# Masked attention on one core: the mask added by sixteen 32x32 pieces of the TensorE array, once for two steps

### What does this kernel compute?

```python
q, k, v = (einsum('nd,hdk->hnk', h, W) for W in (Wqs, Wks, Wvs))     # 8 heads of 64
scores = einsum('hqk,hmk->hqm', q, k) * 64 ** -0.5
scores = scores + 0.01 * eye - 1e16 * (1.0 - adj)
att = softmax(scores, axis=-1)
x = x + einsum('hqm,hmk,hko->qo', att, v, Wo)
```

### What was edited?

The low query parts stay in quarters of 64x64, now for both steps of a burst one after the other. Then the mask is added for both steps together by sixteen matmuls of 32x32: piece (r, u) takes 32 partitions of the mask, r, and writes 32 partitions of the scores, u; r also says which of the two steps and which half of its buffer. The mask tile is stored for that in four groups of 32 partitions, and the key tiles of the steps are numbered by `key_tile`. Each block's mask comes in 16 transfers of 32 partitions (the first block's in 32, in two parts) where there were 8 of 64 partitions. The shared waits on the mask move with it.

```diff
--- before.py
+++ after.py
@@ -1564,14 +1564,18 @@
     CA = 640
     OB = 2
     NOB = QS // OB
-    MC = 2
-    MJ = NJ // MC
+    R = 4
+    B32 = P // R
+    NQ = NT // R
+    QC = NQ * P
+    FIRST = [(0, NQ // 2), (NQ // 2, NQ)]
+    WHOLE = [(0, NQ)]
     ITEM_INC = 16 * 7
-    MASK_INC = 16 * 4
-    assert S % BURST == 0 and LAG % BURST == 0 and LAG < NJ
+    MASK_INC = 16 * R * R
+    assert BURST == 2 and R == 2 * BURST and NJ == NQ * BURST and S % BURST == 0 and LAG % BURST == 0 and LAG < NJ
     with ExitStack() as ctx:
         s = Scope(nc, ctx, "at")
-        mask = s.sb("mask", [P, 2, 2, QS, HC], F16)
+        mask = s.sb("mask", [P, 2, R, QS, QC], F16)
         ks = s.sb("ks", [P, 2, N], F16)
         kd = s.sb("kd", [P, 2, HC], F16)
         v = s.sb("v", [P, 2, NT * VC], F16)
@@ -1589,7 +1593,8 @@
         psS = s.ps("psS", [P, SLOTS, 2 * QB])
         psO = s.ps("psO", [P, NOB, 512])
 
-        mask_in = [[s.sem(f"mask_in{k}{m}") for m in range(MC)] for k in range(2)]
+        first_mask_in = [s.sem(f"first_mask_in{m}") for m in range(len(FIRST))]
+        mask_in = [s.sem(f"mask_in{k}") for k in range(2)]
         item_in = [s.sem(f"item_in{k}") for k in range(2)]
         v_in = [s.sem(f"v_in{k}") for k in range(2)]
         scored = s.sem("scored")
@@ -1640,13 +1645,13 @@
             for b in range(NB):
                 if b > 1:
                     pool.wait_ge(scored, (b - 1) * H * NJ)
-                for m in range(MC):
-                    cols = slice(m * MJ * P, (m + 1) * MJ * P)
-                    for r in range(2):
-                        for u in range(2):
-                            pool.dma_start(mask[r * dh:(r + 1) * dh, b % 2, u, :, cols],
-                                           maskD[b * QS:(b + 1) * QS, u * dh:(u + 1) * dh, r * HC + m * MJ * P:r * HC + (m + 1) * MJ * P]
-                                           .rearrange("q p n -> p q n")).then_inc(mask_in[b % 2][m], 16)
+                for m, (n0, n1) in enumerate(WHOLE if b else FIRST):
+                    for r in range(R):
+                        group = slice(r * B32, (r + 1) * B32)
+                        for u in range(R):
+                            pool.dma_start(mask[group, b % 2, u, :, n0 * P:n1 * P],
+                                           maskD[b * QS:(b + 1) * QS, u * B32:(u + 1) * B32, r * QC + n0 * P:r * QC + n1 * P]
+                                           .rearrange("q p n -> p q n")).then_inc(mask_in[b % 2] if b else first_mask_in[m], 16)
             spread_bad(nc, pool, bad, bad_ready, bad_spread)
 
         def place(g):
@@ -1655,33 +1660,46 @@
 
         @block.tensor
         def _(pe):
-            def score_quarters(g):
+            def key_tile(j, half):
+                return half * NJ + (j % BURST) * NQ + j // BURST
+
+            def score_low(g):
                 it, j, k = place(g)
-                b = it // H
                 if g >= SLOTS:
                     pe.wait_ge(exp_done, g - SLOTS + 1)
                 if j == 0:
                     pe.wait_ge(item_in[k], (it // 2 + 1) * ITEM_INC)
-                if j % MJ == 0 and it % H == 0:
-                    pe.wait_ge(mask_in[b % 2][j // MJ], (b // 2 + 1) * MASK_INC)
+                kt = key_tile(j, 0)
                 for u in range(2):
                     to = slice(u * dh, (u + 1) * dh)
-                    keys = slice(j * P + u * dh, j * P + (u + 1) * dh)
-                    for r, of in enumerate((ks, kd)):
-                        rows = slice(r * dh, (r + 1) * dh)
-                        nc.tensor.matmul(psS[to, g % SLOTS, r * QB:(r + 1) * QB], of[rows, k, keys], qb[rows, k, :],
+                    keys = slice(kt * P + u * dh, kt * P + (u + 1) * dh)
+                    for half, of in enumerate((ks, kd)):
+                        rows = slice(half * dh, (half + 1) * dh)
+                        nc.tensor.matmul(psS[to, g % SLOTS, half * QB:(half + 1) * QB], of[rows, k, keys], qb[rows, k, :],
                                          start=True, stop=False, skip_group_check=True)
-                for u in range(2):
-                    to = slice(u * dh, (u + 1) * dh)
-                    for r in range(2):
-                        rows = slice(r * dh, (r + 1) * dh)
-                        nc.tensor.matmul(psS[to, g % SLOTS, r * QB:(r + 1) * QB].rearrange("p (q n) -> p q n", n=P), c.mask_ident[rows, rows],
-                                         mask[rows, b % 2, u, :, j * P:(j + 1) * P], start=False, stop=False, skip_group_check=True)
+
+            def add_mask(g):
+                it, j, k = place(g)
+                b, n = it // H, j // BURST
+                if it % H == 0:
+                    if b == 0 and n in (0, NQ // 2):
+                        pe.wait_ge(first_mask_in[n // (NQ // 2)], MASK_INC)
+                    if b > 0 and n == 0:
+                        pe.wait_ge(mask_in[b % 2], (b + 1) // 2 * MASK_INC if b % 2 else b // 2 * MASK_INC)
+                tiles = [(r, u, slice(r * B32, (r + 1) * B32), slice(u * B32, (u + 1) * B32)) for u in range(R) for r in range(R)]
+
+                def scores(r, to):
+                    half, x = divmod(r, BURST)
+                    return psS[to, (g + x) % SLOTS, half * QB:(half + 1) * QB]
+
+                for r, u, rows, to in tiles:
+                    nc.tensor.matmul(scores(r, to).rearrange("p (q n) -> p q n", n=P), c.mask_ident[rows, rows],
+                                     mask[rows, b % 2, u, :, n * P:(n + 1) * P], start=False, stop=False, skip_group_check=True)
 
             def score_whole(g):
                 it, j, k = place(g)
                 for r in range(2):
-                    kt = r * NJ + j
+                    kt = key_tile(j, r)
                     mm = nc.tensor.matmul(psS[:, g % SLOTS, r * QB:(r + 1) * QB], ks[:, k, kt * P:(kt + 1) * P], qa[:, k, :],
                                           start=False, stop=True, skip_group_check=True)
                 mm.then_inc(scored, 1)
@@ -1706,7 +1724,9 @@
 
             for g in range(0, S + LAG, BURST):
                 for x in range(g, min(g + BURST, S)):
-                    score_quarters(x)
+                    score_low(x)
+                if g < S:
+                    add_mask(g)
                 for x in range(g, min(g + BURST, S)):
                     score_whole(x)
                 for x in range(max(0, g - LAG), g - LAG + BURST):
```

### What does the profiler show before the change?

One profiled execution on the slowest core, in us unless ns is written; L12 is line 12 of the kernel. 1 busy time (PEld: TensorE's weight loads), 2 busy tenths in 40 slices (PEclk: granted clock), 3 DMA queues, 4 the chain that ended last, 5 costly groups with the idle time before them and its releaser, 6 DMA issues. The chain is left out here.

```text
span 2848.5 us, 80313 instructions
## 1 busy us (share of the span) xinstructions
PE 2690.3 (94%) x33712; PEld 1787.7 (63%) x33712; DVE 2172.3 (76%) x3226; ACT 1963.6 (69%) x2552; POOL 64.2 (2%) x105
## 2 busy tenths in 40 slices
PE   5969999996999699999999999999999999999989
PEld 2548888884444256666666666666666666666644
DVE  5566777763333289999999999999999999999954
ACT  3632222223333289999999999999999999999931
POOL 0000000002000100000000000000000000000000
PEclk9989999997999899999999999999999999999999
DMA  4046666655332483463463464464464464434354
GB/s 136 0 157 246 251 257 250 250 214 168 122 107 93 124 201 106 109 161 99 117 160 97 115 154 107 103 160 114 102 158 116 102 155 118 101 98 111 88 209 151
DMA packets 155162, 404.86 MB, mean 142 GB/s; under 512 B 49056, under 2 KB 90016, under 8 KB 130272
## 3 DMA queue, kind: packets, MB, share of 16 engines
q1 hardware_dynamic: 141824, 352.97, 41.2%
q0 software_dynamic: 13024, 47.45, 7.0%
HBM read 316.41 MB, written 83.95 MB: 141 GB/s over the span
## 5 line engine op out<-in xcount | busy, mean ns | idle before, releaser
L1748 DVE TENSOR_TENSOR at_plo<-at_e,at_phi 128x1024 f16<-128x1024 f32 x1024 | 1254.7, 1225 | 109.9 <-ACT at_phi L1724 80.4
L1721 ACT ACTIVATE at_e<-at_psS 128x1024 f32<-128x1024 f32 x1024 | 1062.0, 1037 | 116.1 <-PE at_psS L1685 115.6
L1701 PE MATMUL at_psO<-at_v,at_phi 128*128 128x129 f16 x8192 | 785.2, 221 | 1.4 <-issue 0.8
L1703 PE MATMUL at_psO<-at_v,at_plo 128*128 128x65 f16 x8192 | 771.6, 193 | 0.8 <-issue 0.7
L1701 PEld LDWEIGHTS at_psO<-at_v,at_phi 128*128 128x128 f16 x8192 | 727.0, 97 | 70.7 <-issue 16.8
L1703 PEld LDWEIGHTS at_psO<-at_v,at_plo 128*128 128x128 f16 x8192 | 721.5, 98 | 54.7 <-issue 1.9
L1724 ACT ACTIVATE at_phi<-at_psS 128x640 f16<-128x640 f32 x1024 | 739.0, 722 | 0.0
L1685 PE MATMUL at_psS<-at_qa,at_ks 128*128 128x512 f16 x2048 | 531.8, 382 | 0.0
L595 PE MATMUL ga_psO<-l_emx,ga_colsT 128*128 128x260 f16 x4096 | 460.6, 273 | 1.4 <-DVE ga_colsT L643 1.4
L1672 PE MATMUL at_psS<-at_qb,at_ks 64*64 64x512 f16 x2048 | 405.6, 389 | 30.6 <-DMA at_kd<-k_high 28.6
L595 PEld LDWEIGHTS ga_psO<-l_emx,ga_colsT 128*128 128x128 bf16 x4096 | 394.7, 97 | 60.3 <-issue 1.7
(11 more groups left out here) (117 smaller groups left out, 1433.4 us busy)
## 6 DMA issues: line engine op xcount, KB each, us to landing
at_v<-v_parts SPq DMA_DIRECT2D x64, 1032.0 KB, 5.5
ga_rows<-in_adj SPq DMA_DIRECT2D x32, 2048.0 KB, 7.7
mask_tiles<-ga_mask SPq DMA_DIRECT2D x32, 1024.0 KB, 3.9
at_mask<-mask_tiles POOLq DMA_DIRECT2D x64, 512.0 KB, 20.4
at_ks<-k_high SPq DMA_DIRECT2D x64, 512.0 KB, 5.4
at_ks<-k_low SPq DMA_DIRECT2D x64, 512.0 KB, 7.0
at_kd<-k_high SPq DMA_DIRECT2D x64, 256.0 KB, 7.5
v_parts<-qkv_v SPq DMA_DIRECT2D x64, 129.0 KB, 2.0
```

The costliest lines, as they stand in the source:

```text
L1701: nc.tensor.matmul(o_cols, phi[:, g % PB, qc], v[:, k, kt * VC:(kt + 1) * VC], start=j == 0 and r == 0 and q % OB == 0, stop=False, skip_g ...
L1703: mm = nc.tensor.matmul(o_cols[:, 0:dh + 1], plo[:, g % PB, qc], v[:, k, kt * VC:kt * VC + dh + 1], start=False, stop=False, skip_group_ch ...
L1721: nc.scalar.activation(e[:, g % EB, :], psS[:, g % SLOTS, :], ACT.Exp, scale=scale / W_SCALE).then_inc(high_done, 1)
L1748: nc.vector.tensor_tensor(plo[:, g % PB, :], e[:, g % EB, :], phi[:, g % PB, :], ALU.subtract).then_inc(lo_done, 1)
```

### How fast was the old version?

| what | value |
|---|---|
| time, median of 3 | 2851.17 us |
| the profiled execution: its time, its span | 2850.05 us, 2848.5 us |
| TensorE (PE) busy | 2690.3 us (94%) |
| VectorE (DVE) busy | 2172.3 us (76%) |
| ScalarE (ACT) busy | 1963.6 us (69%) |
| mask matmuls, L1678 | x4096, 397.6 us busy, 377 ns mean of one |
| low query parts, L1672 | 2 x2048, 405.6 and 405.8 us busy, 389 ns |
| high query parts, L1685 | x2048, 531.8 us busy, 382 ns |
| application, L1701 and L1703 | 2 x8192, 785.2 and 771.6 us busy |
| mean granted TensorE clock | 0.979 |

### What did the forecast say?

TensorE was taken to set the pace of 512 bursts: 0.215 - 0.10 - 0.05 = 0.065 us saved a burst, 33 us in all, less 3 us at the start, giving 2822 us, range 2785 to 2862 us.

### Faster or slower?

Run time stayed within half a per cent, up by 0.31%.

The kernel after takes 2859.67 us (median of 7 runs, 2857.15 to 2861.81) against 2851.17 us before: ratio 1.0031, 95% interval 1.0020 to 1.0043. It is slower by 0.3%, where a gain of 1% was forecast. The profiled execution of after, the quickest of the seven, has a span of 2855.6 us, 7.1 us more than before; the traces account for these 7.1 us and not for the rest of the 8.5 between the medians.

The account below looks back on a forecast made before the run.

Parts of the forecast that it names:

- One mask round for both steps: In each burst on TensorE, sixteen 32x32 pieces side by side serve both steps in one mask round, saving 0.215 us.
- a further switch of the array's shape: In each burst on TensorE, the added change from 64x64 to 32x32 was taken to cost 0.10 us.
- sixteen starts: In each burst's mask round, starting sixteen pieces one after another was estimated to cost 0.05 us.
- The strongest way to a slower kernel: In the mask round, sixteen pieces do not overlap as four do; round 0.4 us or more, about 2900 us; slower: 0.19.
- All of the 33 us is on the path: Over layer 2's 512 attention bursts, the whole gain shortens the kernel, since ScalarE's 5.6% idle share would cover 96 us.
- The start of the stage costs 3 us: At the start of layer 2's attention, more and smaller mask transfers, with halved runs in the first block, cost 3 us.

### Why was the prediction wrong?

The change made the kernel slower, 2859.67 us against 2851.17 us, where 2822 us was forecast. That this lies inside the stated range of 2785 to 2862 us is luck: the forecast was of a gain, and its case for a slower kernel did not come about. The main cause is that TensorE ran out of instructions while the mask of the next block was loaded: 27.3 us of pauses where before had 5.3 (what the bursts take over the median burst, summed over blocks 1 to 6 of eight, 64 bursts of two steps each). With the same TensorE stream and the sixteen mask transfers of a block issued one by one over the block ahead, the pauses were 1.9 us and the kernel took 2831.82 us, 28 us less than the kernel after and 0.65% less than before. The rest of the miss is the start of the stage, 10.3 us late where 3 us was allowed, and its end, 7.4 us longer, which the forecast left out.

Point by point:

- *One mask round for both steps saves 0.215 us, a further switch of the array's shape costs 0.10 us, and sixteen starts 0.05 us; net 0.065 us a burst, 33 us in all.* Right. The median burst fell from 3.359 to 3.293 us, by 0.066 us. The switch shows as 0.10 us on top of 0.215 us of streaming, and the starts of the sixteen pieces spread over 45 ns (0.43 us in all, 0.385 us for one). That the 0.05 us came so near is in part luck: the spread that the forecast read for four matmuls, 13 ns, would give 65 ns for sixteen. The Trainium skill, "TensorEngine Tiling (Array Packing)", Key Properties, says that a change of the tiling mode drains TensorE; the trace agrees in kind, with 0.10 us. The Trainium skill, "TensorE: Matmul & The Clock Gate", Measured speedup vs the span model, counts about 4 ns for each further tile; the trace agrees with 3 ns.
- *The strongest way to a slower kernel: sixteen pieces do not run side by side, about 2900 us.* This did not come about. They do run side by side, 0.43 us for all; the slower time came from elsewhere.
- *All of the 33 us is on the path, because ScalarE and VectorE have idle time.* This is the step that failed. It was true inside a burst, and ScalarE and VectorE did not stop TensorE. But the sum counted TensorE's time only as streaming and switches, and not its instructions. A burst went from 52 to 60 pairs of weight load and matmul and became shorter: 31 instructions a microsecond (104 in 3.36 us) became 36 (120 in 3.29 us). In quiet stretches that made no difference. While the next block's mask and the keys and values of the next items kept the DMA engines 0.80 busy (1225 to 1275 us), TensorE stopped for 3.2 us in that stretch, for nothing that the profile could name. In each of its 13 pauses over 0.75 us an instruction packet of 16 KB had ended 1.2 to 1.75 us before TensorE went on, and it stopped each time at the same place in a block of 256 instructions, which is what one packet brings (TensorE starts 255 for each). In 10 of the 13 the packet landed when TensorE had nothing left to start.
- What separates the causes: with eight of the sixteen pieces left out and the transfers unchanged the pauses fell to 13.5 us, so the density of the instructions counts. With the old TensorE stream and the new small transfers they stayed at 4.9 to 6.5 us, so the transfers' form alone does not make them. Without mask loads after the second block they were 0.7 us, so the traffic is needed for them. The old stream lost only 0.6 us from 1225 to 1275 us with the DMA engines 0.86 busy, so a full DMA alone does not make them either. The margin was thin before the change: in the old kernel's five pauses over 0.75 us, of 0.9 to 1.03 us, the packet landed with 17 to 34 instructions to go, half a microsecond to one at its rate. Not settled is why half of the pieces, at 32 instructions a microsecond, give 13.5 us where the old stream gives 4.9 at 31: the order of the instructions or chance in where the packets fall may have a part. The packets' records do not name the engine that they serve; that it is TensorE follows from the two counts, 255 instructions for each packet and stops at whole multiples of 256 from one another.
- *The start of the stage costs 3 us, for more and smaller transfers.* The mechanism was right and the size too small. It was 10.3 us at the sixteenth burst, 11.4 us with the faster bursts taken off. With the new cut of the transfers in the old kernel the sixteenth burst began 11.3 us late, and the kernel took 2864.08 us against 2849.69. TensorE stood idle for 14.6 us in two waits on the first block's mask where it had waited 1.1 us, and 4.8 us less on the keys ahead of them (23.8 and not 28.6). With smaller transfers the mask came later (1003.0 and 1023.6 us for its two halves, where it was 997.1 and 1013.6) and the keys sooner.
- *The end of the stage* was not in the sum. From the last burst's start to the end it was 133.3 us, where it had been 125.9. The last attention matmul stands at nearly the same time in both traces (2729.16 and 2729.48 us), and TensorE passes the barrier behind it 13.4 us later instead of 5.6. It waits there for GpSimd, whose DRAIN at the end of the stage takes 9.64 us where it took 1.79. Over all seven traces the time from the last burst's start to the end is 123.3 to 125.1 us once the DRAIN is taken off. What sets the DRAIN's length stays open, and no run was made for it; it is not the number of mask transfers, for 144 of them went with 9.64 us in the new kernel and with 4.41 us in the old one with the new cut, and 48 with 4.41 us.

The account of the two traces: -33 us for 495 shorter bursts, +22 us of pauses, +10.3 us at the start, +7.4 us at the end: +7 us, and the spans differ by 7.1.

The Trainium skill, "Runtime: NRT & Kernel Launch", Instruction fetch mechanics, says that each engine's sequencer fetches its code in blocks of 16 KiB through a DMA queue of its own while it runs, and that the cost is mostly hidden. The trace agrees on the packets (259 of 16,384 bytes in all); that the cost is mostly hidden held in the quiet stretches, and for the old stream of 31 instructions a microsecond with the DMA engines 0.86 busy, but not for the new one of 36 at 0.80.

### What carries over to other kernels?

A change that puts more and smaller instructions into an engine that never waits has to be costed in instructions a microsecond as well as in streaming time, above all where bulk transfers share the DMA engines with the code. Pauses put down to "issue" that come together behind each bulk load are the sign, and counting the engine's instructions from one pause to the next is the test: here they were whole multiples of 256. Spreading that load over the time at hand, with the same transfers, took 28 us off here. When a tile is split into more transfers, look at how soon its first user needs it: here an issue took nearly as long for 128 KB as for 512, and the mask lost its share of the DMA engines to the keys. And look at what every engine does at the barrier behind the stage; it was not TensorE that was late there.

### What did the runs show of the hardware that was not expected?

Sixteen 32x32 matmuls of 512 columns with sixteen different mask pieces ran side by side at full rate: 0.43 us for all, 0.385 us for one. TensorE paused for 1.2 to 2.6 us from start to start, each time at the edge of a block of 256 of its instructions and behind a late packet of them, at 36 instructions a microsecond with the DMA engines 0.80 busy; at 0.53 it did not in that stretch, and at 31 instructions a microsecond and 0.86 it lost 0.6 us. Cutting 512 KB mask transfers into 128 KB and 256 KB ones, with the same bytes, cost 14.4 us of the old kernel's time, 11.3 us of it before burst 16. GpSimd's DRAIN at the end of the stage took from 1.79 to 9.64 us, and the whole kernel waited for it.
